# Expert routing on VectorE: best two of each group of eight by wide operations, and the matches of a group of sequences in one operation

**Profile.** One profiled execution on the slowest core, in us unless ns is written; L12 is line 12 of the kernel. 1 busy time (PEld: TensorE's weight loads), 2 busy tenths in 40 slices (PEclk: granted clock), 3 DMA queues, 4 the chain that ended last, 5 costly groups with the idle time before them and its releaser, 6 DMA issues.

```text
span 3070.5 us, 74104 instructions
## 1 busy us (share of the span) xinstructions
PE 2159.4 (70%) x25288; PEld 1740.8 (57%) x25289; DVE 1738.7 (57%) x4405; ACT 1091.6 (36%) x2141; POOL 962.4 (31%) x1140
## 2 busy tenths in 40 slices
PE   3999788888883695599999995594432345777760
PEld 2666577888883364377777774362321224766750
DVE  3666557777776334578878775344646652222225
ACT  2343267777772132222222220131221211443430
POOL 1111301001004544200000002232377772777771
PEclk9999779989895798599999995696555567989885
DMA  1000000000003123000000003203011333433326
GB/s 79 1 0 0 24 12 16 13 16 15 13 16 114 53 63 87 15 1 0 0 0 0 0 1 133 50 28 112 18 49 47 80 84 79 109 93 98 98 62 246
DMA packets 123058, 147.91 MB, mean 48 GB/s; under 512 B 27199, under 2 KB 103547, under 8 KB 121147
## 3 DMA queue, kind: packets, MB, share of 16 engines
q1 hardware_dynamic: 97779, 98.63, 11.2%
q0 software_dynamic: 25088, 46.59, 4.6%
HBM read 90.24 MB, written 59.36 MB: 49 GB/s over the span
## 4 chain that ended last, share of the span: by engine, by line
PE 38%; DVE 21%; issue 17%; POOL 12%; ACT 4%; DMA 3%; SPq 2%; DVEq 2%; POOLq 0%; ACTq 0%
POOL m_sorted_x L2000 7%; POOL m_y L2023 4%; DVE scratch L1274 4%; PE psum L819 4%; PE psum L837 3%; PE psum L1374 3%; PE psum L2147 2%; PE psum L1368 2%; PE psum L2153 2%; PE psum L2173 2%; PE psum L1395 2%; ACT scratch L926 2%; DVE scratch L2492 1%; DVE scratch L350 1%; PE psum L1343 1%
## 5 line engine op out<-in xcount | busy, mean ns | idle before, releaser
L2000 POOL DMA_INDIRECT m_sorted_x<-scratch x352 | 342.8, 974 | 127.8 <-issue 101.3
L2469 DVE COPY scratch<-psum 88x512 f32<-88x512 f32 (+2 forms) x156 | 107.3, 688 | 421.2 <-PE psum L2160 415.7
L926 ACT ACTIVATE scratch<-psum 128x1024 bf16<-128x1024 f32 x320 | 322.4, 1049 | 25.1 <-PE psum L819 24.2
L2023 POOL DMA_INDIRECT m_y<-xnT,scratch x224 | 220.4, 984 | 224.9 <-ACT xnT L2265 159.0
L819 PE MATMUL psum<-scratch 128*128 128x128 bf16 x2560 | 213.2, 230 | 64.2 <-ACT scratch L926 47.4
L2153 PE MATMUL psum<-scratch,xnT 128*128 x784 | 189.5, 388 | 88.0 <-issue 57.5
L837 PE MATMUL psum<-scratch 128*128 128x32 bf16 x7680 | 245.8, 178 | 0.1
L837 PEld LDWEIGHTS psum<-scratch 128*128 128x128 bf16 x7680 | 231.6, 97 | 0.2 <-ACT scratch L926 0.2
L2023 POOL DMA_INDIRECT m_y<-scratch x200 | 196.7, 984 | 97.3 <-issue 48.5
L1274 DVE RECIPROCAL scratch<-psum 128x512 f32<-128x512 f32 x64 | 214.9, 3358 | 20.0 <-PE psum L1388 20.0
L819 PEld LDWEIGHTS psum<-scratch 128*128 128x128 bf16 x2560 | 166.2, 103 | 82.2 <-ACT scratch L926 53.5
(11 more groups left out here) (350 smaller groups left out, 5098.0 us busy)
## 6 DMA issues: line engine op xcount, KB each, us to landing
scratch<-m_sorted_x SPq DMA_DIRECT2D x432, 65.0 KB, 1.8
scratch<-m_y SPq DMA_DIRECT2D x16, 1024.0 KB, 6.0
scratch<-in_m_up SPq DMA_DIRECT2D x1, 5808.0 KB
m_sorted_x<-scratch POOLq DMA_INDIRECT x352, 2.3
m_sorted_x<-in_m_pad SPq DMA_DIRECT2D x83, 65.0 KB, 2.6
scratch<-scratch SPq DMA_DIRECT2D x32, 168.0 KB, 2.5
scratch<-in_ctx SPq DMA_DIRECT2D x2, 2048.0 KB, 11.2
scratch<-m_y SPq DMA_DIRECT2D x16, 256.0 KB, 2.7
```

What stands on the lines that cost most here:

```text
L926: nc.scalar.activation(oh[n % 4], places_at[n % 2], ACT.Relu).then_inc(rla.sem, 1)
L2000: nc.gpsimd.indirect_dma_start(out=sorted_x, out_offset=bass.IndirectOffsetOnAxis(ap=index[i][:, n:n + 1], axis=0), in_=staged[i][:, n * R ...
L2023: nc.gpsimd.indirect_dma_start(out=y_rows, out_offset=bass.IndirectOffsetOnAxis(ap=y_index[q][:, i:i + 1], axis=0), in_=ys[q % RING][:, i ...
L2469: nc.vector.tensor_copy(hTs[u % 2][0:rows], bank[6 + u % 2][0:rows, :]).then_inc(hc.sem, 1)
```

**Starting point.**

| what | value |
|---|---|
| median of 3 runs | 3077.24 us (3070.5 to 3081.83) |
| profiled execution, its own time | 3072.37 us |
| its span in the trace | 3070.5 us |
| busy: PE, DVE, ACT, POOL | 70%, 57%, 36%, 31% of the span |
| routing of m1, m2, m3 in the trace | about 950 to 1030, 1875 to 1960, 2160 to 2500 us |

**Task.**

```python
logits = x @ gate_w.T                                  # T = 4096 tokens, E = 64
scores = jax.nn.sigmoid(logits)
scores_for_choice = scores + gate_bias[None, :]
grp = scores_for_choice.reshape(T, 8, 8)               # 8 groups of 8 experts
group_scores = jnp.sum(jax.lax.top_k(grp, 2)[0], axis=-1)
_, gidx = jax.lax.top_k(group_scores, 4)
...
masked = jnp.where(emask > 0, scores_for_choice, 0.0)
_, topk_idx = jax.lax.top_k(masked, 8)
topk_w = jnp.take_along_axis(scores, topk_idx, axis=1)
topk_w = topk_w / (jnp.sum(topk_w, axis=-1, keepdims=True) + 1e-20) * 2.5
...
out = routed + shared                                  # chosen experts, and one shared MLP
```

**Modification.** In `GroupedTop8.dve` (m3 only) the 32 `max` instructions, each over one group of 8 experts of one sequence, are replaced by operations over all 32 groups of a token: the largest (reduce), where it stands (compare), how often it stands there (reduce), the largest of what is left, and the largest again where it stands twice. In `rank` (m1, m2 and m3) the loops over the sequences of a group, one comparison and one multiplication for each sequence, become one comparison and one multiplication over four-dimensional views.

```diff
+BELOW = 1.0e38
...
-        super().__init__(core, arena, tag, 64, 24, 1, group)
+        super().__init__(core, arena, tag, 64, 29, 1, group)
...
-        self.hold()
-        for i in range(self.group * 8):
-            ins = nc.vector.max(top[:, i, :], v8(choice)[:, i, :])
-        c.link(ins)
-        c.link(nc.vector.tensor_tensor(gs, top[:, :, 0], top[:, :, 1], ALU.add))
+        n8 = self.group * 8
+        first, second, times, other = (self.top[:, i * n8:(i + 1) * n8] for i in range(4, 8))
+        at_first, rest = self.gt, self.cum
+        c.link(nc.vector.tensor_reduce(first, v8(choice), X, ALU.max))
+        c.link(nc.vector.tensor_tensor(v8(at_first), v8(choice), first.unsqueeze(2).to_broadcast([P, n8, 8]), ALU.is_equal))
+        nc.vector.tensor_reduce(times, v8(at_first), X, ALU.add)
+        c.link(nc.vector.scalar_tensor_tensor(rest, at_first, -BELOW, choice, ALU.mult, ALU.add))
+        c.link(nc.vector.tensor_scalar(other, times, 1.5, -BELOW, ALU.is_lt, ALU.mult))
+        nc.vector.tensor_reduce(second, v8(rest), X, ALU.max)
+        c.link(nc.vector.tensor_tensor(other, other, first, ALU.add))
+        c.link(nc.vector.tensor_tensor(second, second, other, ALU.max))
+        c.link(nc.vector.tensor_tensor(gs, first, second, ALU.add))
...
-                for b in range(group):
-                    ins = nc.vector.tensor_tensor(
-                        found4[:, b], key[:, b * experts:(b + 1) * experts].unsqueeze(1).to_broadcast(pairs[:1] + pairs[2:]),
-                        best3[:, b, :].unsqueeze(2).to_broadcast(pairs[:1] + pairs[2:]), ALU.is_equal)
-                c.link(ins)
-                for b in range(group):
-                    ins = nc.vector.tensor_tensor(
-                        found4[:, b], found4[:, b],
-                        router.comb[:, b * experts:(b + 1) * experts].unsqueeze(1).to_broadcast(pairs[:1] + pairs[2:]),
-                        ALU.mult)
-                c.link(ins)
+                c.link(nc.vector.tensor_tensor(found4, be(key).unsqueeze(2).to_broadcast(pairs),
+                                               best3.unsqueeze(3).to_broadcast(pairs), ALU.is_equal))
+                c.link(nc.vector.tensor_tensor(found4, found4, be(router.comb).unsqueeze(2).to_broadcast(pairs), ALU.mult))
```

**Effect.** Change in run time: +0.25%.

The changed kernel takes 3084.76 us (median of 31 runs, 3077.12 to 3105.26) against 3077.79 us of the kernel before (31 runs, 3070.5 to 3088.28). The ratio is 1.0025, 95% interval 1.0015 to 1.0034: slower by 0.15 to 0.34%, some 7 us, clear of noise. That is not the gain that was forecast (3071 us), and it lies above the forecast range of 3061 to 3081 us, though within half a per cent of the kernel before.

A forecast was written before the change was run, and what follows sets the result against it. The prediction took the chain of waits as the bound: VectorE and TensorE throughout m2, GpSimd's scatters through m3's middle routings. Savings of 3.8 + 1.9 + 0.2 = 5.9 us from 3077.2 gave 3071 us, range 3061 to 3081.

The forecast's parts named there:

- gives 0.2 us at most: m3's routing: slower maxima and faster merged matches cancel; only first and last routings lie on the path; 0.2 us at most.
- second stage: m2's routing: one operation replaces eight, twice, saving 0.96 us a group; all four groups on the path, 3.8 us.
- first: m1's routing: same saving as m2, counting only in the first and last of four groups, 1.9 us.
- The step behind it: m3: GpSimd's scatters run back to back through the chain of waits, so only the first and last routing count.
- The maxima: m3's routing: replacing 32 maxima (about 2.3 us) by the new sequence (2.7 us) loses about 0.4 us a routing.
- The rival forecast for slower: m3's merged matches: four-dimensional broadcast views at half speed cost 9 us, giving about 3080 us; chance of slower 0.06.

**Why the prediction was wrong.**

**The main cause.** In the last expert stage's routing, GpSimd's scatters, 32 for each group of sequences, run back to back and set the pace. (A scatter is GpSimd's indirect DMA that sends 128 rows to their slots; a match is VectorE's comparison, or multiplication, that finds each pick's slot and weight.) Each merged match is one 2.29 us VectorE operation with both inputs in SBUF, and a scatter that begins during it takes 2.0 to 2.8 us instead of 0.96. The 256 scatters grew from 249.9 to 265.2 us, and that routing from 319.0 to 330.5 us. With one input of each match moved to PSUM, at the same 2.29 us, the scatters fell to 248.7 us and the kernel to 3070.33 us, faster by 0.07 to 0.35% than the kernel before, which took 3076.45 us beside it.

**What failed: that the last stage "gives 0.2 us at most".** The sum was -3.8 (second stage), -1.9 (first) and -0.2 us (last). The last term measured +11.5 us. The step behind it was that VectorE's work between the first and the last routing lies off the path, so what it does there costs nothing. Nothing waited for it there in the trace before, but it was taken to be free for that reason alone: the sum had no term for what VectorE's operations do to GpSimd, the engine on the path, while both run. That term was the whole loss. From the first scatter of the first group to that of the seventh, 264.4 us became 277.9 us (2198.56 to 2462.97 in the kernel before, 2205.16 to 2483.02 in the changed one). Some 2.4 us of these 13.4 us came back at the last routing: the scatter that released it landed in 2.40 us, not 4.76 us.

**A sign was in the trace before.** There, too, a scatter that began during the first four matches of 512 elements was slower, by 0.2 us. GpSimd, then VectorE, second routing of the kernel before:

```profile
2227.76 1.18 POOL L2000 DMA_INDIRECT m_sorted_x<-scratch  x1 [0.30 <-issue]
2229.25 0.96 POOL L2000 DMA_INDIRECT m_sorted_x<-scratch  x1 [0.30 <-issue]
...
2226.82 2.50 DVE L2369 TENSOR_TENSOR scratch<-scratch 128x512 f32<-128x512 f32 x4
```

Between short operations the scatter gets its turn: its longest delay was 0.54 us beside matches of 0.6 to 0.7 us (1.50 instead of 0.96 us), 1.0 us beside halves of 1.2 us (each merged match cut in two), and 1.9 us beside merged matches of 2.29 us, so never more than the one operation that was running. Merging four matches made that one operation nearly four times as long.

**What the Trainium skill says of it.** The Trainium skill, "SBUF — State Buffer", section "Who interferes with whom", states that a VectorE instruction with two SBUF inputs contends with a GpSimd instruction that reads SBUF, and that one with at most one SBUF input, outside the two-port modes, does not. This case agrees on both sides: 2.0 us and more beside the matches with two SBUF inputs, 0.96 us with one of them in PSUM, 0.95 us beside the one-input reduction. That GpSimd's part here is a read (of the list of slots, or the like) no run shows.

**What held.** The maxima: replacing the 32 maxima by eight operations cost 0.4 us a routing, as forecast (2.89 against 2.5 us, the addition behind them included). With only the merged matches of the last stage and the old maxima the kernel took 3088.29 us, ratio 1.0033, so the maxima are not the cause. The second stage gave 3.8 us, as forecast; the first 1.4 of the forecast 1.9 us. That -5.2 us hid nearly half of the loss.

**The rival forecast for slower** was that the wide broadcast views run at half speed, which would have given about 3080 us. They ran at the full pace, 2.29 us for 2048 elements, as the plain reduction did. That this rival pointed the right way, and came within 5 us, is luck: its mechanism was absent.

**The doses.** With the matches in halves of 1.2 us the scatters summed to 257.2 us and their longest was 1.97 us; with the matches put back to one operation a sequence they summed to 249.6 us, and the kernel was level with before (ratio 0.9984 to 1.0018), where its stretches promised 0.9987. There the last stage's routing took 1.7 us more than before: the slower maxima in the first routing, and two waits of GpSimd for a VectorE routing that had ended only 0.88 us ahead of it before. So in four of six groups the work between the first and the last routing lay off the path by less than a microsecond. Half a microsecond of the 1.7 us stays unexplained.

**What to carry to other kernels.**

When GpSimd's indirect DMAs set the pace, look at which VectorE operations with two SBUF inputs run beside them: here a match of 2.29 us held back a DMA that began while it ran by up to 1.9 us, so fewer and longer operations can cost more than many short ones. Moving one of the two inputs to PSUM removed the wait here and kept the merged operation. An engine off the path is not free when it shares something with the one on it.

**What was not expected of the hardware.**

A held scatter ends at a fixed distance, 0.83 us, after the end of the match that held it (all 14 in the changed kernel), while the match itself keeps its length (2.29 us beside scatters and in the first routing, without them): between these two the wait falls on GpSimd alone. Some short VectorE operations do take longer in the routings beside scatters, such as a `TENSOR_SCALAR` on 128x4 with up to 0.39 us instead of 0.17; what causes that is not shown.
